# Moving scatters between gathers, and another gate and slot arithmetic, in a two-layer graph kernel

**Profiler page.** One profiled execution on the slowest core, in us unless ns is written; L12 is line 12 of the kernel. 1 busy time (PEld: TensorE's weight loads), 2 busy tenths in 40 slices (PEclk: granted clock), 3 DMA queues, 4 the chain that ended last, 5 costly groups with the idle time before them and its releaser, 6 DMA issues.

```text
span 2255.4 us, 27635 instructions
## 1 busy us (share of the span) xinstructions
PE 1703.3 (76%) x7580; PEld 1165.5 (52%) x7580; DVE 994.3 (44%) x2243; ACT 451.4 (20%) x994; POOL 1299.7 (58%) x1287
## 2 busy tenths in 40 slices
PE   1635798999999005997058988888855599999996
PEld 1435565777877002443023333333325488888885
DVE  8966798211111827452046666666665411111110
ACT  1444552222221001221000000000002132333331
POOL 0257783777777757777757777777730133333332
PEclk9856998999999557999566566665555699999998
DMA  7310000122221063742043333333352476666664
GB/s 179 115 37 7 3 4 15 39 67 43 62 55 40 13 192 104 245 157 69 2 146 105 105 105 105 105 105 105 105 114 65 141 196 194 193 195 191 192 192 131
DMA packets 196711, 239.01 MB, mean 106 GB/s; under 512 B 61181, under 2 KB 157122, under 8 KB 196194
## 3 DMA queue, kind: packets, MB, share of 16 engines
q1 hardware_dynamic: 127730, 146.29, 20.3%
q0 software_dynamic: 55792, 78.77, 15.5%
q10 hardware_dynamic: 13120, 13.11, 1.7%
HBM read 168.74 MB, written 68.19 MB: 105 GB/s over the span
## 4 chain that ended last, share of the span: by engine, by line
POOL 34%; PE 30%; issue 14%; DVE 12%; DMA 7%; ACT 1%; DVEq 0%; SPq 0%; POOLq 0%; ACTq 0%
POOL arena L635 11%; POOL rec_c L601 11%; POOL pay L617 11%; PE psum L1175 10%; PE psum L1187 10%; DMA arena<-tab_rel,arena 5%; PE psum L1141 2%; PE psum L960 2%; DVE arena L1542 1%; POOL arena L623 1%; PE psum L1068 1%; PE psum L1006 1%; DVE got L1296 1%; PE psum L1165 1%; DVE arena L1260 1%
## 5 line engine op out<-in xcount | busy, mean ns | idle before, releaser
L1141 PE MATMUL psum<-arena,hot 128*128 128x256 f32 x832 | 437.6, 637 | 173.4 <-DMA arena<-tab_rel,arena 157.4
L601 POOL DMA_INDIRECT rec_c<-arena x392 | 415.2, 1059 | 119.5 <-issue 119.5
L635 POOL DMA_INDIRECT arena<-tab_rel,arena x416 | 393.3, 946 | 142.3 <-issue 96.3
L1141 PEld LDWEIGHTS psum<-arena,hot 128*128 128x128 f32 x832 | 191.0, 284 | 420.1 <-issue 150.1
L617 POOL DMA_INDIRECT pay<-tab_src,src_sorted x256 | 243.3, 950 | 108.4 <-issue 77.7
L657 POOL DMA_INDIRECT acc_out<-arena,slot_ids x64 | 101.9, 1592 | 282.3 <-DVE arena L1902 185.1
L1588 DVE TENSOR_SCALAR hot<-psum,arena 128x128 f32<-128x128 f32 x416 | 170.1, 410 | 185.8 <-PE psum L1141 177.9
L1175 PE MATMUL psum<-arena 128*128 128x256 f32 x1024 | 228.0, 382 | 0.8 <-ACT arena L886 0.8
L1187 PE MATMUL psum<-arena 128*128 128x256 f32 x1024 | 226.3, 380 | 0.0
L1175 PEld LDWEIGHTS psum<-arena 128*128 128x128 f32 x1024 | 196.1, 192 | 27.6 <-ACT arena L886 1.2
L1187 PEld LDWEIGHTS psum<-arena 128*128 128x128 f32 x1024 | 192.5, 190 | 24.5
(11 more groups left out here) (372 smaller groups left out, 1825.2 us busy)
## 6 DMA issues: line engine op xcount, KB each, us to landing
arena<-in_L_ffn_W SPq DMA_DIRECT2D x64, 1024.0 KB, 5.4
tab_rel<-arena SPq DMA_DIRECT2D x104, 256.0 KB, 2.3
tab_y<-arena ACTq DMA_DIRECT2D x20, 640.0 KB, 3.4
arena<-tab_y SPq DMA_DIRECT2D x20, 640.0 KB, 8.8
arena<-tab_rel,arena POOLq DMA_INDIRECT x416, 2.8
rec_c<-arena POOLq DMA_INDIRECT x392, 2.1
arena<-in_L_ffn_W SPq DMA_DIRECT2D x8, 512.0 KB, 5.5
pay<-tab_src,src_sorted POOLq DMA_INDIRECT x256, 2.4
```

The costliest lines, as they stand in the source:

```text
L601: pool.indirect_dma_start(rec_c, bass.IndirectOffsetOnAxis(ap=pk[:, c, 3:4].bitcast(I32), axis=0), pk[:, c, :], None).then_inc(slot, 16)
L635: pool.indirect_dma_start(rel_rows[:, j % 16, :], None, tab_rel, bass.IndirectOffsetOnAxis(ap=index_rel[:, j:j + 1], axis=0)).then_inc(slo ...
L1141: pe.matmul(ps[q % 4][:, 0:D], hot[:, q % 4, :], rel_rows[:, w * 8 + q, :], start=True, stop=True).then_inc(s("rel_spread"), 1)
```

**Timings so far.**

| | before |
|---|---|
| median of 3 runs | 2258.27 us |
| profiled execution, its time / its span | 2257.17 us / 2255.4 us |
| TensorE matmul busy | 1703.3 us (76%) |
| VectorE busy | 994.3 us (44%) |
| ScalarE busy | 451.4 us (20%) |
| GpSimd busy | 1299.7 us (58%) |
| chain that ended last, by engine | GpSimd 34%, TensorE 30%, issue 14%, VectorE 12%, DMA 7% |

**Reference program.**

```python
def _L1_gnn_ref(h, norm, weight, edge_src, edge_dst, edge_type):
    transformed = jnp.einsum('ni,rio->rno', h, weight)
    msg = transformed[edge_type, edge_src] * norm[:, None]
    agg = jax.ops.segment_sum(msg, edge_dst, num_segments=h.shape[0])
    return jax.nn.relu(agg)

def _L1_ffn_ref(x, Wg, bg, W1, b1, W2, b2):          # 8 experts, top 2
    gate_logits = xf @ Wg + bg
    top_w, top_i = jax.lax.top_k(gate_logits, TOP_K)
    top_w = jax.nn.softmax(top_w, axis=-1)
    w_dense = jnp.sum(jax.nn.one_hot(top_i, E) * top_w[..., None], axis=1)
    for e in range(E):
        h = jax.nn.gelu(xf @ W1[e] + b1[e], approximate=False)
        out = out + w_dense[:, e:e + 1] * (h @ W2[e] + b2[e])

x = x + _L0_gnn_ref(_layernorm(x), edge_index, ...)
x = x + _L0_ffn_ref(_layernorm(x), ...)      # its scores come from attention over 32768 edges of its own
x = x + _L1_gnn_ref(_layernorm(x), edge_weight, ...)
x = x + _L1_ffn_ref(_layernorm(x), ...)
```

**Change tried.** The order of the scatter batches and their sizes change: 24 of the 392 scatters stand between the groups of value gathers (`a1`, `a2`, `a3`), and `c1` to `c4` go from 64, 48, 56, 224 to 60, 64, 66, 178. `x_final` is signalled in five groups. The gate's transposes read the rows before their layer norm (`X`), and mean and deviation enter afterwards through `gate_bias` and `rstd`. The ranking is by two maxima. The slot one-hots are 16-bit, four numbers side by side, in three groups for 13 quads.

```diff
-        for key, n in (("c1", 64), ("c2", 48), ("c3", 56), ("c4", CC - 168)):
+        SCATTERS = {"a1": 12, "a2": 6, "a3": 6, "c1": 60, "c2": 64, "c3": 66, "c4": CC - 214}
...
-            for t in range(NB):
-                g, w, q = t // BIG_TILES, t // BIG_TILES % 2, t % BIG_TILES
+            def values(g):
                 if g >= 2:
                     pool.wait_ge(s("val_used"), g - 1)
...
+            values(0)
+            values(1)
             pool.wait_ge(s("places"), 1)
             pool.wait_ge(s("pad_out"), 16)
+            for g in range(2, GROUPS):
+                scatter(f"a{g - 1}")
+                values(g)
             scatter("c1")
...
-            act.activation(gates[:, :, 0:E1], gates[:, :, 0:E1], ACT.Exp).then_inc(s("answered"), 1)
+            act.activation(tmpn[:], tmpn[:], ACT.Exp).then_inc(s("answered"), 1)
...
-                    pe.wait_ge(s(f"xn_{k}"), t + 1)
+                    if k == "gate":
+                        pe.wait_ge(s("x_final"), min(t // BIG_TILES, GROUPS - 1) + 1)
+                    else:
+                        pe.wait_ge(s(f"xn_{k}"), t + 1)
...
-                    row = tok_rows[:, t, :] if k == "gate" else xn[:, u, :]
+                    row = X[:, t, :] if k == "gate" else xn[:, u, :]
...
+            pe.wait_ge(s("x_final"), 1)
+            for kt in range(KT):
+                mm = pe.matmul(ps[4][:, 0:E1], ones_f[:], wgate_sb[:, kt, :], start=(kt == 0), stop=(kt == KT - 1))
+            mm.then_inc(s("gate_sums"), 1)
             tiles("gate", wgate_sb)
...
-                mm = pe.matmul(ps[2][:, 0:2 * UNITS], lane_hot[:, n, :], id_parts[:, n].rearrange("p k u -> p (k u)"),
+                mm = pe.matmul(ps[2][:, 0:2 * UNITS], lane_hot[:, n // 4, :, n % 4], id_parts[:, n // 4, :, n % 4],
...
-            ch(dve.scalar_tensor_tensor(out=X[:, 0:NT, :], in0=agg_c, scalar=0.0, in1=X[:, 0:NT, :], op0=ALU.max, op1=ALU.add))
-            dve.sem_inc(s("x_final"), 1)
+            for g in range(GROUPS):
+                lo, hi = score_group(g)[0], score_group(g)[-1] + 1
+                dve.scalar_tensor_tensor(out=X[:, lo:hi, :], in0=agg_c[:, lo:hi, :], scalar=0.0, in1=X[:, lo:hi, :], op0=ALU.max, op1=ALU.add).then_inc(s("x_final"), 1)
...
-            ch(tt(gates[:], gates[:], bgate_b[:].unsqueeze(1).to_broadcast([P, NT, E1]), ALU.add))
-            top2(1, E1, lower1)
...
+            ch(tt(gates[:], gates[:], per_token(rstd), ALU.mult))
+            ch(tt(gates[:], gates[:], gate_bias[:], ALU.add))
+            def pick_first(values, best, c):
+                ch(red(best[:], values, AX.X, ALU.max))
+                ch(tt(at_top, values, per_token(best), ALU.is_equal))
+                ch(tt(at_top, at_top, per_expert(first_e[:]), ALU.mult))
+                ch(red(here_top[:], at_top, AX.X, ALU.max))
+                ch(tt(ranked[:, :, c, :], at_top, per_token(here_top), ALU.is_equal))
+            here_top = var
+            pick_first(gates[:], gy, 0)
+            ch(dve.scalar_tensor_tensor(out=rest, in0=ranked[:, :, 0, :], scalar=-BIG, in1=gates[:], op0=ALU.mult, op1=ALU.add))
+            pick_first(rest, tmpn, 1)
...
-            for e in range(E1):
-                ch(dve.scalar_tensor_tensor(out=bf2[0:1, 0:MT], in0=iota_tile[0:1, 0:MT], scalar=bend[0:1, e:e + 1], in1=bf2[0:1, 0:MT],
-                                            op0=ALU.is_ge, op1=ALU.add))
+            ch(tt(ended, iota_tile[0:1, 0:MT].unsqueeze(2).to_broadcast([1, MT, E1]), bend[0:1, :].unsqueeze(1).to_broadcast([1, MT, E1]), ALU.is_ge))
+            ch(red(bf2[0:1, 0:MT], ended, AX.X, ALU.add))
...
-            for g in range(GROUPS):
-                lo, hi = g * 10, g * 10 + 10
-                ch(tt(lane_hot[:, lo:hi, :], lanes[:, lo:hi].unsqueeze(2).to_broadcast([P, 10, P]),
-                      iota_row[:].unsqueeze(1).to_broadcast([P, 10, P]), ALU.is_equal))
...
+            for lo, hi in ((0, 4), (4, 8), (8, QUADS)):
...
+                ch(tt(uh, numbers(unit_h, UNITS), iota_quad[:, 0:UNITS, :].unsqueeze(1).to_broadcast([P, n, UNITS, 4]), ALU.is_equal))
+                ch(tt(id_parts[:, lo:hi, 0:UNITS, :], uh, numbers(id_high[:].rearrange("p t c -> p (t c)"), UNITS), ALU.mult))
+                ch(tt(id_parts[:, lo:hi, UNITS:2 * UNITS, :], uh, numbers(id_low, UNITS), ALU.mult))
+                ch(tt(lane_hot[:, lo:hi], numbers(lane_h, P), iota_quad[:, 0:P, :].unsqueeze(1).to_broadcast([P, n, P, 4]), ALU.is_equal))
```

More of the change, by code:

```diff
@@ L92, in graph_layers @@
         lower0 = sb("lower0", [P, E0, E0])
-        lower1 = sb("lower1", [P, E1, E1])
+        first_e = sb("first_e", [P, E1])
+        gate_bias = sb("gate_bias", [P, NT, E1])
+        unit_h = sb("unit_h", [P, NT * 2], F16)
+        lane_h = sb("lane_h", [P, NT * 2], F16)
+        id_low = sb("id_low", [P, NT * 2], F16)
         xn = sb("xn", [P, 2, D])
@@ L106, in graph_layers @@
         slot_unit = sb("slot_unit", [P, NT, 2])
-        id_high = sb("id_high", [P, NB])
+        id_high = sb("id_high", [P, NT, 2], F16)
         slot_ids = sb("slot_ids", [P, 2 * MT], I32)
@@ L293, in graph_layers @@
         PAIR0 = 16384
-        ranked = part(PAIR0 + 2 * NT * E1 * E1, NT, 2, E1)
-        pairs = part(PAIR0, NT, E1 * E1)
-        pairs2 = part(PAIR0 + NT * E1 * E1, NT, E1 * E1)
+        ranked = part(PAIR0, NT, 2, E1)
+        at_top = part(PAIR0 + NT * 2 * E1, NT, E1)
+        rest = part(PAIR0 + NT * 3 * E1, NT, E1)
+        place_of = part(PAIR0 + NT * 4 * E1, NT * 2, E1)
         half = KT * F1 * P
@@ L313, in graph_layers @@
         UNITS = 2 * MT
[L314 to L317, removed]
+        QUADS = NT * 2 // 4
+        unit_hot = pay[:].rearrange("p c r -> p (c r)").bitcast(F16)[:, 0:QUADS * UNITS * 4].rearrange("p (h u r) -> p h u r", u=UNITS, r=4)
+        lane_hot = part(PAIR0, QUADS, P * 4, dt=F16).rearrange("p h (l r) -> p h l r", r=4)
+        id_parts = part(PAIR0 + QUADS * P * 2, QUADS, 2 * UNITS * 4, dt=F16).rearrange("p h (u r) -> p h u r", r=4)
+        assert 2 * UNITS == P and PAIR0 + QUADS * P * 4 <= ARENA and NT % 2 == 0 and 4 * QUADS == 2 * NT
         block = ctx.enter_context(nc.Block())
@@ L366, in graph_layers @@
                                                 "std_agg", "top_exp0", *(f"std_rel{g}" for g in range(GROUPS)), "std_gate", "top_exp1"))}
+        SCATTERS = {"a1": 12, "a2": 6, "a3": 6, "c1": 60, "c2": 64, "c3": 66, "c4": CC - 214}
         C_AT, C_NEXT = {}, 0
-        for key, n in (("c1", 64), ("c2", 48), ("c3", 56), ("c4", CC - 168)):
+        for key, n in SCATTERS.items():
             C_AT[key], C_NEXT = C_NEXT, C_NEXT + n
         assert C_NEXT == CC
[L373 to L377, removed]
+        STAGES = [("val0", BIG_TILES * 2, 0), ("val1", BIG_TILES * 2, BIG_TILES), ("a1", 16, 0), ("val2", BIG_TILES * 2, 0), ("a2", 16, 0),
+                  ("val3", BIG_TILES * 2, BIG_TILES), ("a3", 16, 0), ("val4", BIG_TILES * 2, 0), ("c1", 16, 0), ("start", 16, 0), ("c2", 16, 0),
+                  ("src", 16, 0), ("c3", 16, 0), ("sum", 16, 0), ("c4", 16, 0), ("rel", 16, 0)]
+        COUNT = {**SCATTERS, **{f"val{g}": BIG_TILES for g in range(GROUPS)}, "start": NB, "src": CB, "sum": NB, "rel": TC}
+        SLOTS = {name: slots for name, slots, first in STAGES}
+        FIRST = {name: first for name, slots, first in STAGES}
         START, END = {}, {}
         at = [0] * 16
-        for name, slots, step, n in STAGES:
+        for name, slots, first in STAGES:
             START[name] = list(at)
-            for j in range(n):
-                at[j % slots] += step
+            for j in range(COUNT[name]):
+                at[(first + j) % slots] += 16
             END[name] = list(at)
@@ L392, in landed @@
             per = SLOTS[key] // 2
-            base, step = START[key][w * per + q] + STEP[key], STEP[key]
+            base, step = START[key][w * per + q] + 16, 16
             return base + step * (g // 2) if early else (g - w) * (step // 2) + base
         def slot_free(key, j):
-            return START[key][j % SLOTS[key]] + STEP[key] * (j // SLOTS[key])
+            k = FIRST[key] + j
+            return START[key][k % SLOTS[key]] + 16 * ((k // SLOTS[key]) - (1 if k % SLOTS[key] < FIRST[key] else 0))
         assert CC <= 512
@@ L517, in _ @@
                         sp.dma_start(tr[t * P:(t + 1) * P, q * 512:(q + 1) * 512], rel_out[q][:, t % 2, :]).then_inc(s(f"rel_out{t % 2}"), 16)
-            sp.wait_ge(s("x_final"), 1)
+            sp.wait_ge(s("x_final"), GROUPS)
             sp.dma_start(acc_out.rearrange("(t p) d -> p t d", p=P), X[:]).then_inc(s("acc_started"), 16)
@@ L571, in _ @@
             ch(pool.iota(node_id[:], [[P, NT]], base=0, channel_multiplier=1, allow_small_or_imprecise_dtypes=True))
[L572 to L575, removed]
+            ch(pool.memset(lower0[:], 1.0))
+            ch(pool.affine_select(out=lower0[:], in_=lower0[:], compare_op=ALU.is_gt, fill=0.0, base=0,
+                                  pattern=[[1, E0], [-1, E0]], channel_multiplier=0))
```

(100 more changed lines are left out.)

**Forecast.** The prediction took chains, not busy engines, as the bound: GpSimd's scatters first, then a VectorE, ScalarE and TensorE chain. 2258 - 58 (scatters) - 18 (gate and slots, 20 less 2) = 2182 us, range 2170 to 2199.

**Outcome.** Run time went down by 3.4%.

The changed kernel takes 2180.31 us (median of 4 runs, 2179.27 to 2181.26) beside 2257.98 us of the kernel before (median of 4 runs): a ratio of 0.9656, 95% interval 0.9639 to 0.9672, or 77.7 us less.

The account below looks back on a forecast made before the run.

Parts of the forecast that it names:

- The bound of the first part: Up to the relation gathers: GpSimd's scatters of the second list set the end; 46 fewer in the last batch save 58 us.
- VectorE's stop at 1054 us: Before the relation gathers: the last batch would end about 1069 us, still after VectorE stopped, so all 58 us count.
- The third: GpSimd's 23.1 us gap before the sum gathers: 10 moved scatters, 13 us, would fit.
- The second: GpSimd's 30.7 us gap before the source gathers: 16 moved scatters, 20 us, would fit.
- the first gap: GpSimd's 24.7 us between value gathers: 20 scatters net, 25 us, go into it and the batch behind.
- The overrun: Between value gathers: scatters exceed two of three gaps by some 8 us; the next batch, four shorter, had slack.
- 1.5 forecast: Gate's raw-row transposes: copies end perhaps 1.5 us sooner, as ScalarE's square root still precedes them in program order.
- 9.7 + 3 - 3.5: Gate: five passes go, 9.7 us; shorter expert and slot arithmetic saves 3 us; two maxima and scaling add 3.5 us.
- 10 forecast, for VectorE's share alone: Slot one-hots: 16,640 16-bit elements at 0.67 ns each take 11 us instead of 21.
- The collision: Start of the last experts: the first token gathers now meet the expert weight loads, costing 2 us.
- The prediction's way to a slower kernel: VectorE's scans hold moved scatters, ten at 8.3 us, sixteen at 3.1 us, giving 2268 us; chance of slower 0.03.

**Why the prediction was right.**

**The bound of the first part.** The prediction read the last scatter as what ends the stage, since VectorE stood still for 79.7 us until the sorted list, read back behind it, was loaded. The runs show that: with the scatter part alone the kernel took 57.5 us less, and the relation gathers started at 1085.06 instead of 1142.73 us. This is the main cause of the result: 46 of the 224 scatters of the last batch, which took 1.26 us each there (0.96 us and 0.30 us of issue), went to places where GpSimd had stood idle, and 46 x 1.26 = 58 us; the whole change moved that start by 57.7 us.

The path between the two is another than VectorE's standstill suggests. The first relation gather waits for the last write of the table of relation products (its release is `DMA tab_rel<-arena`), and SyncE, in program order, issues the last 12 of these writes behind the load of the sorted list, and that load behind the last scatter. In the kernel after:

```profile
1046.71 13.90 PE L1015 MATMUL psum<-arena,xTs 128*128 128x512 f32 x32
...
1070.24 0.32 SPq L523 DMA_DIRECT2D arena<-rec_c  x1
1070.61 10.75 SPq L526 DMA_DIRECT2D tab_rel<-arena  x12
```

TensorE had finished the products at 1060.6 us, and VectorE's pass over the list, which the gathers also need, ended at 1076.56 us; yet the gathers began at 1085.03 us. So the last scatter did set the time, but up to 8.5 us behind it (an estimate: the difference of the last two times) may be the price of SyncE's order; putting the writes ahead of the load was not tried. The prediction took VectorE's stop at 1054 us as the point behind which a scatter counts. VectorE was not done there: its last two copies of products wait for these writes and run at 1078.97 us. TensorE's end at 1060.6 us is the better mark, and since the last scatter ended behind that too (1069 us), all 58 us counted.

**The gaps.** It forecast that two gaps (30.7 and 23.1 us) hold 16 and 10 scatters and that the first (24.7 us in three pieces) overruns by some 8 us, which the slack behind it takes up. The third shrank to 10.4 us (12.7 used, 13 forecast). The second shrank to 5.0 us: 25.7 us were used and not 20, because a scatter costs more there than the 1.26 us of the sum. The 64 scatters of that batch took 99.0 us, 1.55 us each with the issue, since 36 of them lasted 1.24 to 2.03 us, held by 16-bit passes of VectorE (the last section shows how). The sixteen still fitted. The slack behind the first gap was there: before the change GpSimd had also stood idle for 5.3 us ahead of the segment starts, and these are gone. The overrun did reach VectorE: it waited 1.5 us for the value gathers of the third group,

```profile
127.63 0.18 DVE L1506 TENSOR_TENSOR share<-left,got 128x20 f32<-128x20 f32 x1 [1.51 <-DMA got<-tab_val,ends]
...
128.26 0.18 DVE L1509 TENSOR_TENSOR share<-share,share_of 128x20 f32<-128x20 f32 x1
...
132.72 0.18 DVE L1512 TENSOR_REDUCE share_of<-share 128x5 f32<-128x20 f32 x1 [4.28 <-ACT share L769]
```

but its next step waits for ScalarE's exponential, and came at 132.72 us (132.75 us before). A late gather costs nothing where its consumer waits for something later.

**What was not seen in it.** "Fits into the idle time" was taken gap by gap. With 20 scatters more taken from the last batch into the second gap, which had room for four, nothing was gained (2182.07 us where the kernel before took 2260.58): the source gathers had slack to give, VectorE taking them at 738.17 us anyway, but the delay ran on through GpSimd's fixed order to the sum gathers, 20.1 us late, and to the relation products. With 8 more ahead of the sum gathers, in the 10.4 us left there, 9 us more were gained (86.9 instead of 77.7 us). The room is that before the next gather that somebody waits for, not that of the gap itself.

**The gate.** Of the gate and slot part the prediction took 20 us, less 2 us for token gathers colliding with weight loads. With this part alone the kernel took 20.1 us less. By steps, in the whole change: the earlier transposes 1.5 us (1.5 forecast); pairwise ranking out, two maxima and shorter arithmetic in, 9.46 us (forecast 9.7 + 3 - 3.5 = 9.2); one-hots 8.72 us to the first token gather (10 forecast, for VectorE's share alone). VectorE saved 9.7 us there (from 20.9 to 11.2 us, first one-hot to last), but three groups instead of five leave TensorE 18 products behind the last of them instead of 10, and VectorE waited 2.45 us instead of 1.40 for their sum. The collision did not come: the last experts take 481.78 us from the first token gather, as before (481.76). That term came from no measured row, and it was wrong by its 2 us. The one-hots fell 1.3 us short, which hardly shows because the steps, 20.7 us together, had been taken as 20. Without the collision the sum gives 2180 us, where 2180.3 us were measured; that it comes so close is in part luck, as such small errors cancel.

**Why the raw rows saved so little.** The forecast blamed the square root that stands ahead of ScalarE's gate copies in program order. With the square root moved behind 16 tiles' copies and nothing else changed, the kernel took 91.7 us less than before instead of 77.7. So the early signal of the rows was worth next to nothing by itself; the engine that had to act on it stood in a wait of its own.

**What to carry to other kernels.**

Where one engine issues work for several consumers in a fixed order, find the item whose end releases the chain, and move into earlier idle time whatever stands ahead of it without being needed earlier; count the room not at the gap but at each later item in that order which a consumer is already waiting for. When an input is made available sooner, look in every engine between it and its use for an instruction that waits for something later. Parts that lie one behind the other on the chain, with nothing of theirs in common, add up: 57.5 and 20.1 us alone, 77.7 us together.

**What the runs showed of the hardware.**

GpSimd's scatters are held by certain VectorE passes until these have ended. From the timeline of the kernel after: a scatter beside a pass with one input in PSUM, which is not held; three beside passes with both inputs in SBUF, which are; then the scans that follow:

```profile
306.41 0.36 DVE L1361 TENSOR_TENSOR arena<-psum,arena 128x200 f32<-128x200 f32 x1
306.42 0.96 POOL L609 DMA_INDIRECT rec_c<-arena  x1 [0.30 <-issue]
...
371.09 1.22 DVE L1382 TENSOR_TENSOR pay<-split_f,iota_quad 128x2048 f16<-128x2048 f16 x1
371.11 2.03 POOL L609 DMA_INDIRECT rec_c<-arena  x1 [0.30 <-issue]
...
738.52 2.29 DVE L1636 TENSOR_TENSOR arena<-arena,pay 128x1024 f32<-128x1024 f32 x1 [3.59 <-DMA rec_c<-arena]
738.61 3.04 POOL L609 DMA_INDIRECT rec_c<-arena  x1 [0.30 <-issue]
...
758.27 8.69 DVE L1664 TENSOR_TENSOR arena<-arena,pay 128x4096 f32<-128x4096 f32 x1 [0.67 <-ACT arena L852]
759.50 8.30 POOL L609 DMA_INDIRECT rec_c<-arena  x1 [0.30 <-issue]
...
767.00 12.95 DVE L1563 TENSOR_TENSOR_SCAN arena<-arena 128x256 f32<-128x256 f32 x20
```

In each of the last three pairs the pass started first, and a scatter that otherwise takes 0.96 us ends 0.83 to 0.84 us after it, whether it then lasts 2.03, 3.04 or 8.30 us (738.61 + 3.04 = 741.65 against 738.52 + 2.29 = 740.81; 767.80 against 766.96). The rule is not picked from three: in the batch ahead of the source gathers all 36 scatters of 1.24 us and more end 0.82 to 0.84 us after a 16-bit pass over two SBUF inputs that started ahead of them. Eight others there start right behind a pass of 0.36 us that reads one input from PSUM, as the first pair shows, and take 0.95 to 0.96 us. Beside the 20 scans the scatters took 0.95 to 0.98 us. The Trainium skill says of this, in "SBUF — State Buffer", section "SBUF: two separate sides", that VectorE and GpSimd share a pair of ports under an exclusive lock, which a VectorE operation with two SBUF inputs, where it starts first, holds for its whole duration against a GpSimd operation that reads SBUF. The trace agrees for these element-wise passes over two inputs, and shows no such hold by the 20 scans; that a scatter counts as an operation that reads SBUF is not shown by itself.

The prediction's way to a slower kernel was that VectorE's scans hold the moved scatters: ten ahead of the sum gathers at 8.3 us each, sixteen ahead of the source gathers at 3.1 us. What held scatters here are the element-wise passes and not these scans. The ten came after the long passes (782 to 796 us) and took 0.95 to 0.98 us. The sixteen did meet passes, but short ones: the longest scatter of their batch lasted 2.03 us, and the 3.1 us were those of a scatter in the later batch.

The 16-bit one-hots ran at about the 0.67 ns an element that the prediction took from another line of the kernel before: 1024 elements in 0.69 us and 2048 in 1.22 us (0.68 and 0.60 ns), against 1280 in 1.49 us (1.16 ns) with an f32 input. The passes of the kernel after over 2048 elements, with count, busy time in us and mean in ns:

```profile
L1923 DVE TENSOR_TENSOR arena<-lane_h,iota_quad 128x2048 f16<-128x2048 f16 x2 | 2.4, 1224 | 0.1
```

The Trainium skill gives 1224 ns for 2048 bf16 elements in "VectorE: DVE Perf Modes", section "The perf-mode tier table (the rule you actually need)", for a two-input operation at twice its normal rate. The trace agrees, with a mean of 1224 ns for as many f16 elements.
